# A recurrent layer gated by a mixture of experts: tiles of 128 instead of 256 tokens, with the blocks of one tile spread over eight slots

## The chip, the cores and the metric

The kernel runs on the 8 cores of one Trainium2 chip. Each core takes one of the 8 sequences (2048 tokens of 1024 features); nothing is exchanged between cores. The metric is the device time of the slowest core in microseconds. The profile is one execution, taken on the slowest of its cores, core 5.

## The reference

The reference, cut to one layer, for one sequence:

```python
xn = layernorm(x)                                  # 2048 x 1024
s  = recurrent(xn)                                 # second-order linear recurrence over the tokens, 256 states, 2 channels
# experts: 16, each with gate and up 1024 -> 1408 and down 1408 -> 1024
scores = sigmoid(xn @ gate_w.T)                    # the best 2 of 4 groups, then the best 4 experts of a token
y  = sum over the 4 experts e of a token: w[e] * (silu(xn @ gate[e].T) * (xn @ up[e].T)) @ down[e].T
y += (silu(xn @ shared_gate.T) * (xn @ shared_up.T)) @ shared_down.T     # shared, inner size 2 x 1408
out = x + s * silu(y)
```

The shared part is computed as two further experts, over all tokens: one ahead of the routed experts and one behind them.

## The kernel before, in words

**Ahead of the experts.** 16 tiles of 128 tokens are normalised on VectorE (L896 to L912), turned on TensorE (L546), and the gate's scores are computed in fp32 (L532). The normalised tokens go to DRAM as `xn`.

**Steps.** The experts are then computed in 63 steps `n` of 256 tokens (two halves of 128): 8 steps with the first shared expert (`N0 = 8`), 47 routed steps (`NR = 47`), and 8 with the second shared expert. The tokens of an expert fill whole steps; 47 steps are enough for any routing, and those that a routing leaves over run all the same. One step is, on TensorE:

- `turn_x` (L561): 2 x 8 transposes of `xt` (128 tokens) into `ps_t`; VectorE copies them to `xgT` (L1248).
- `gate_up(n, j)`, j = 0 to 5 (L579): two inner blocks of 128 (one for j = 5), gate into `ps_g`, up into `ps_u`. Each matmul has a 128x128 piece of the weights as its stationary operand and 256 tokens as its moving columns. 22 (11 inner blocks, gate and up) x 8 = 176 matmuls of 256 columns. ScalarE takes the silu of `ps_g` into `sil` (L773), VectorE multiplies by `ps_u` into `act` (`times_up`, L1242). There are two buffers each of `ps_g`, `ps_u` and `sil`.
- `down(n - 1, t)` (L602): the product of `act` with the down weights, of the step before, for each half t of 128 tokens: 2 x 2 x 11 matmuls of 512 columns into the two `ps_y`. ScalarE copies these to `ysb` (L780), SyncE stores them.

**Weights.** One expert's weights (33792 columns of bf16 in `wset`) are in four blocks: three of gate and up and one of down. They are in SBUF once. GpSimd loads each block of the next expert (fp32 in DRAM, cast by the DMA; L487) when the last matmul of the step before that reads the block has ended. For a step of the same expert the same indirect DMAs are issued with an index out of bounds, and move nothing.

**Beside the steps.** In the first steps VectorE works on the routing between its `times_up` (`some(first, SIDE)` and the like: small steps of a few instructions each), and TensorE multiplies by `B` (L654). From step 11 the recurrence runs in 16 chunks, 2 steps each, in three places of a step (`place`, `recur`; L627, L631, L635 on TensorE). In the last 8 steps VectorE adds up the output: `add_pair` (L1341, 4 of a tile: the gathered routed results `yk`), `add_shared` (L1349), `times_s` (L1355), `plus_x` (L1359).

**Order.** All of it is written out by hand: every engine runs its list in program order and waits on semaphores.

## Time and profile before

| | us |
|---|---|
| median of 3 runs | 2280.19 (2268.57 to 2283.22) |
| the profiled execution | 2268.6 |
| its span on core 5, the slowest (others 2233.4 to 2255.6) | 2267.0 |
| TensorE matmuls busy | 2101.1 (93% of the span) |
| TensorE weight loads busy | 1585.5 (70%) |
| VectorE, ScalarE, GpSimd busy | 782.9, 426.4, 597.4 |

Busy time of matmuls is the time in which at least one is under way. Their ends are modelled and neighbours overlap, so the mean of one (274 ns) is not the distance from one to the next; that distance is read from the starts in the order of time. The time of the run is 1.6 us over the span.

### The profile page before, as it was taken

How to read it: one execution, taken by the hardware profiler on the slowest of the kernel's cores; microseconds unless marked ns; L12 is line 12 of the kernel's file. 1: busy time of each engine (PE TensorE's matmuls, PEld its weight loads, DVE VectorE, ACT ScalarE, POOL GpSimd, SP SyncE). 2: the span in 40 equal slices, each digit the busy share in tenths (PEclk: the TensorE clock that was granted, in tenths of full speed). 3: DMA queues.
4: the chain of work that ended last, by engine and by line, in shares of the span. 5: the costliest groups of instructions: out<-in, count | busy, mean ns of one | idle time of the engine just before them, and what ended most of it. 6: DMA issues, size and time to landing. Idle time of an engine off the chain costs nothing.

```text
span 2267.0 us, 40239 instructions; the slowest of 8 cores (2233.4 to 2267.0 us)
## 1 busy us (share of the span) xinstructions
PE 2101.1 (93%) x16109; PEld 1585.5 (70%) x16109; DVE 782.9 (35%) x1522; ACT 426.4 (19%) x742; POOL 597.4 (26%) x605
## 2 busy tenths in 40 slices
PE   4799999788999999999999999999989999979997
PEld 4777677566777777777777776776767677746774
DVE  4433643411333333233233233323211111117777
ACT  3412111111111111111111111111111111211111
POOL 1000000232233323323333332332323333213331
PEclk9999999898999999999999999999999999989999
DMA  8911223985894949599937699847568412597886
GB/s 230 169 52 43 71 64 78 186 154 121 173 183 125 192 115 178 128 177 192 207 94 177 128 197 203 165 107 162 124 127 167 87 50 66 113 243 254 276 270 234
DMA packets 125911, 344.60 MB, mean 152 GB/s; under 512 B 50208, under 2 KB 51360, under 8 KB 109600
## 3 DMA queue, kind: packets, MB, share of 16 engines
q0 software_dynamic: 81808, 216.19, 50.0%
q1 hardware_dynamic: 43920, 125.84, 16.0%
q8 instruction: 131, 2.15, 0.4%
q14 instruction: 52, 0.43, 0.1%
HBM read 957.34 MB, written 78.64 MB: 457 GB/s over the span
## 4 chain that ended last, share of the span: by engine, by line
PE 74%; DMA 14%; DVE 5%; issue 2%; ACT 2%; another core or an unknown queue 1%; POOL 1%; DVEq 0%; ACTq 0%; SPq 0%; POOLq 0%
PE ps_y L602 24%; PE ps_u L579 22%; PE ps_g L579 21%; DMA wset<-w,ldidx 8%; DMA xn<-xnb 3%; PE ps_t L561 2%; DMA xt<-xn,idx_tok 1%; PE ps_s L654 1%; DVE act L1242 1%; ACT sil L773 1%; DMA yk<-ys,slot_i 1%; POOL wset L487 1%; PE ps_s L635 1%; DVE acc L1341 1%
## 5 line engine op out<-in xcount | busy, mean ns | idle before, releaser
L579 PE MATMUL ps_g<-xgT,wset 128*128 128x256 bf16 x5544 | 723.1, 274 | 32.7 <-DVE act L1242 26.1
L579 PE MATMUL ps_u<-xgT,wset 128*128 128x256 bf16 x5544 | 722.8, 274 | 0.7 <-issue 0.6
L487 POOL DMA_INDIRECT wset<-w,ldidx x423 | 422.4, 998 | 1078.7 <-PE ps_u L579 561.9
L602 PE MATMUL ps_y<-wset,act 128*128 128x512 bf16 x2772 | 632.8, 385 | 52.4 <-DMA wset<-w,ldidx 24.0
L579 PEld LDWEIGHTS ps_g<-xgT,wset 128*128 128x128 bf16 x5544 | 538.2, 98 | 116.1 <-issue 47.0
L579 PEld LDWEIGHTS ps_u<-xgT,wset 128*128 128x128 bf16 x5544 | 544.5, 98 | 65.7 <-issue 0.9
L1242 DVE TENSOR_TENSOR act<-sil,ps_u 128x512 bf16<-128x512 f32 x378 | 241.1, 643 | 972.3 <-ACT sil L773 901.8
L602 PEld LDWEIGHTS ps_y<-wset,act 128*128 128x128 bf16 x2772 | 270.6, 99 | 365.6 <-issue 74.7
L773 ACT ACTIVATE sil<-ps_g 128x512 f32<-128x512 f32 x378 | 209.6, 561 | 1187.7 <-PE ps_u L579 1038.2
L780 ACT ACTIVATE ysb<-ps_y 128x512 f32<-128x512 f32 x220 | 131.4, 597 | 465.8 <-PE ps_y L602 452.4
L1248 DVE COPY xgT<-ps_t 128x1024 bf16<-128x1024 bf16 x126 | 87.0, 691 | 354.2 <-PE ps_t L561 351.3
L465 POOL DMA_INDIRECT xt<-xn,idx_tok x94 | 90.7, 965 | 333.0 <-DVE idx_tok L1091 307.9
L519 POOL DMA_INDIRECT yk<-ys,slot_i x64 | 72.5, 1132 | 167.2 <-DVE acc L1349 135.8
L561 PEld LDWEIGHTS ps_t<-cb_sb,xt 128*128 128x128 bf16 x1008 | 67.0, 99 | 57.4 <-issue 31.2
L561 PE MATMUL ps_t<-cb_sb,xt 128*128 128x128 bf16 x1008 | 78.0, 221 | 26.0 <-DVE xgT L1248 22.4
L1341 DVE SCALAR_TENSOR_TENSOR acc<-yk,wts,acc 128x1024 f32<-128x1024 f32 x64 | 82.0, 1282 | 27.4 <-DMA yk<-ys,slot_i 24.5
L532 PEld LDWEIGHTS ps_y<-cf_sb,xn_f 128*128 128x128 f32 x256 | 56.4, 333 | 4.3 <-issue 4.3
L532 PE MATMUL ps_y<-cf_sb,xn_f 128*128 128x16 f32 x256 | 55.2, 367 | 3.8 <-ACT xn_f L761 3.8
L546 PE MATMUL ps_g<-cf_sb,xs 128*128 128x128 f32 x64 | 15.5, 424 | 40.0 <-DVE xs L912 40.0
L546 PEld LDWEIGHTS ps_g<-cf_sb,xs 128*128 128x128 f32 x64 | 12.7, 226 | 40.3 <-issue 40.3
L1264 DVE TENSOR_TENSOR G<-W,bu_in 128x512 f32<-128x512 f32 x64 | 39.9, 683 | 0.0
L631 PE MATMUL ps_s<-cf_sb,G 128*128 128x128 f32 x256 | 34.0, 275 | 0.0
(201 smaller groups left out, 700.1 us busy)
## 6 DMA issues: line engine op xcount, KB each, us to landing
ys<-ysb SPq DMA_DIRECT2D x94, 512.0 KB
wset<-w POOLq DMA_DIRECT2D x14, 1024.0 KB, 31.3
xs<-x SPq DMA_DIRECT2D x16, 512.0 KB, 14.3
xt<-xn SPq DMA_DIRECT2D x32, 256.0 KB, 5.7
y<-ysb SPq DMA_DIRECT2D x16, 512.0 KB
acc<-y SPq DMA_DIRECT2D x16, 512.0 KB
xo<-x SPq DMA_DIRECT2D x16, 512.0 KB, 4.9
out<-xo SPq DMA_DIRECT2D x16, 512.0 KB, 5.2
```

What stands on the lines that cost most here:

```text
L465: gpsimd.indirect_dma_start(out=xt[m % 4][:, :], out_offset=None, in_=xn_d[:, :], in_offset=bass.IndirectOffsetOnAxis(ap=idx_tok[:, m - M0 ...
L487: gpsimd.indirect_dma_start(out=dst, out_offset=None, in_=w_d[b][j][:, :], in_offset=bass.IndirectOffsetOnAxis(ap=ldidx[:, n - N0:n - N0 + ...
L519: gpsimd.indirect_dma_start(out=yk[t % 2][k][:, :], out_offset=None, in_=ys_d[:, :], in_offset=bass.IndirectOffsetOnAxis(ap=slot_i[:, c:c ...
L532: t = tensor.matmul(ps_y[0][:, tt * 16:(tt + 1) * 16], xn_f[tt % 2][:, hc * 128:(hc + 1) * 128], cf[:, CF["gwT"] + hc * 16:CF["gwT"] + (hc ...
L561: t = tensor.transpose(ps_t[:, hc * 128:(hc + 1) * 128], xt[m % 4][:, hc * 128:(hc + 1) * 128], identb)
L579: ins = tensor.matmul(ps[k % 2][:, q * 256:(q + 1) * 256], wset[:, o:o + 128], xgT[n % 2][:, hc * 256:(hc + 1) * 256], start=(hc == 0), st ...
L602: ins = tensor.matmul(ps_y[h][:, :], act[n % 2][:, ic * 256 + t * 128:ic * 256 + (t + 1) * 128], wset[:, o:o + 512], start=(ic == 0), stop ...
L773: scalar.activation(sil[k % 2][:, 0:w], ps_g[k % 2][:, 0:w], AF.Silu).then_inc(s_sil, 1)
L780: scalar.activation(ysb[m % 4][:, h * 512:(h + 1) * 512], ps_y[h][:, :], AF.Copy).then_inc(s_yev, 1)
L1242: vector.tensor_mul(act[n % 2][:, j * 512:j * 512 + w], sil[k % 2][:, 0:w], ps_u[k % 2][:, 0:w]).then_inc(s_m, 1)
L1248: vector.tensor_copy(bass.AP(xgT[m // 2 % 2], (m % 2) * 128, [[2 * H, 128], [256, HC], [1, 128]]), ps_t.ap().rearrange("p (h c) -> p h c", ...
L1341: done(vector.scalar_tensor_tensor(acc[t % 2][:, :], yk[t % 2][k][:, :], wts[:, c:c + 1], acc[t % 2][:, :], ALU.mult, ALU.add))
```

## The change

Tiles of 128 tokens: 16 with the first shared expert (`M0`), 79 routed (`NR`), 16 with the second shared one (`MT` = 111 in all). Time is cut in slots `s`. In slot s the six blocks of gate and up work on six different tiles, block j on tile s - j, and the halves h = 0 and 1 of the down product on tiles s - 6 and s - 7. A block's matmuls have 128 moving columns; gate and up of a block share one PSUM bank (`ps_gu[k % 4]`), with four in turn. The weights are in eight blocks (six of gate and up, two of down), each loaded between its use by one tile and by the next. `act` and `xgT` have 8 buffers, `ysb` 3, `acc` 4. The turned tokens of the first shared pass are stored (`xT`) and read back for the second, which needs no transposes. The recurrence takes a chunk in 3 slots, with its first product on 4 matmuls in place of 8. The small arithmetic on the recurrence's parameters goes from the start of VectorE's list in between the tiles of the layernorm. In the output `add_shared` comes ahead of `add_pair`. The core of the diff:

```diff
-N0 = 8
-NR = 47
+M0 = 16
+NR = 79
+NP = 6
+BW = (256, 256, 256, 256, 256, 128)
+AH0, AH1 = 6, 7
...
+            def gate_up(m, j):
+                k, w = GU_NO[m, j], BW[j]
+                if m == 0 or M0 <= m <= M1:
+                    tensor.wait_ge(*loaded(m, j))
...
+                if k >= 4:
+
+                    tensor.wait_ge(s_m, k - 3)
+                for g in range(2):
+                    for q in range(w // 128):
                         for hc in range(HC):
+                            o = PO[j] + (2 * hc + g) * w + q * 128
                             ins = tensor.matmul(
+                                ps_gu[k % 4][:, g * 256 + q * 128:g * 256 + (q + 1) * 128],
                                 wset[:, o:o + 128],
+                                xgT[m % XR][:, hc * 128:(hc + 1) * 128],
...
+            for s in range(NS):
+                gate_up(s, 0)
+                down(s - AH0, 0)
+                gate_up(s - 1, 1)
+                place(s, 0)
+                gate_up(s - 2, 2)
+                if s + 1 < M1:
+                    turn_x(s + 1)
+                down(s - AH1, 1)
+                gate_up(s - 3, 3)
+                gate_up(s - 4, 4)
+                gate_up(s - 5, 5)
+                place(s, 1)
...
+            def load_block(m, b):
+                if b < NP:
+                    gpsimd.wait_ge(s_gu, GU_NO[m - 1, b] + 1)
                 else:
+                    gpsimd.wait_ge(s_d, DN_NO[m - 1, b - NP] + 1)
...
+            for s in range(NS + 2):
+                t = s - M1
+                if times_up(s, 0):
+                    aside(s)
+                times_s(t - AH1 - 1)
+                add_shared(t - AH0, 0)
+                if times_up(s - 1, 1):
+                    aside(s)
+                plus_x(t - AH1 - 1)
+                place(s, 0)
+                if times_up(s - 2, 2):
+                    aside(s)
+                if s + 1 < M1:
+                    out_x(s + 1)
+                if times_up(s - 3, 3):
+                    aside(s)
+                add_shared(t - AH1, 1)
+                add_pair(t - AH1, 0)
+                if times_up(s - 4, 4):
+                    aside(s)
+                add_pair(t - AH1, 1)
+                if times_up(s - 5, 5):
+                    aside(s)
+                add_pair(t - AH1, 2)
+                add_pair(t - AH1, 3)
+                place(s, 1)
```

TensorE before, in a routed step: both halves of the down product of the step before stand between the second and the third block.

```order
L602 MATMUL ps_y<-wset,act_52 128x512 x22
L561 MATMUL ps_t<-cb_sb,xt_44 128x128 x8
L602 MATMUL ps_y<-wset,act_52 128x512 x22
L561 MATMUL ps_t<-cb_sb,xt_45 128x128 x8
L579 MATMUL ps_g<-xgT_49,wset 128x256 x8
L579 MATMUL ps_u<-xgT_49,wset 128x256 x8
L579 MATMUL ps_g<-xgT_49,wset 128x256 x8
L579 MATMUL ps_u<-xgT_49,wset 128x256 x8
```

TensorE now, one whole slot of the routed stage (L608 is gate and up, L632 down, L586 the transposes, L662 the recurrence); each row of `x32` is one block of 256 inner columns, gate and up, of another tile:

```order
L608 MATMUL ps_g<-xgT_48,wset 128x128 x32
L632 MATMUL ps_y<-wset,act_184 128x512 x11
L608 MATMUL ps_u<-xgT_55,wset 128x128 x32
L662 MATMUL ps_s<-C_bf,x2b 128x512 x4
L608 MATMUL ps_u<-xgT_54,wset 128x128 x32
L586 MATMUL ps_t<-cb_sb,xt_45 128x128 x8
L632 MATMUL ps_y<-wset,act_183 128x512 x11
L608 MATMUL ps_g<-xgT_53,wset 128x128 x32
L608 MATMUL ps_g<-xgT_52,wset 128x128 x32
L608 MATMUL ps_u<-xgT_51,wset 128x128 x16
```

Gate and up have half as many columns to a matmul, and the halves of down stand apart. The down product of a tile (act_184) stands one block (x32) behind that tile's last gate and up block, which ended the slot before.

GpSimd before, one routed step of 256 tokens:

```order
L487 DMA wset<-w_0,ldidx 128x4096
L487 DMA wset<-w_1,ldidx 128x4096
L487 DMA wset<-w_0,ldidx 128x4096
L487 DMA wset<-w_1,ldidx 128x4096
L487 DMA wset<-w_2,ldidx 128x3072
L487 DMA wset<-w_0,ldidx 128x4096
L487 DMA wset<-w_1,ldidx 128x4096
L465 DMA xt_44<-xn,idx_tok 128x1024
L465 DMA xt_45<-xn,idx_tok 128x1024
L487 DMA wset<-w_0,ldidx 128x4096
L487 DMA wset<-w_1,ldidx 128x2048
```

GpSimd now, one slot of 128 tokens:

```order
L511 DMA wset<-w_0,ldidx 128x4096 x2
L511 DMA wset<-w_1,ldidx 128x1536
L511 DMA wset<-w_0,ldidx 128x4096 x3
L511 DMA wset<-w_1,ldidx 128x1536
L511 DMA wset<-w_0,ldidx 128x4096 x2
L511 DMA wset<-w_0,ldidx 128x2048
L486 DMA xt_45<-xn,idx_tok 128x1024
```

The list goes from 11 DMAs to 256 tokens to 11 DMAs to 128 tokens, and the blocks of one expert are asked for over eight slots instead of over one and a half steps.

VectorE before, in the last stage, ends the sum of a tile with `add_shared`, and has all four `add_pair` ahead of it:

```order
L1341 SCALAR_TENSOR_TENSOR acc_187<-yk_0_178,wts,acc_187 128x1024
L1341 SCALAR_TENSOR_TENSOR acc_187<-yk_1_179,wts,acc_187 128x1024
L1341 SCALAR_TENSOR_TENSOR acc_187<-yk_2_180,wts,acc_187 128x1024
L1248 COPY xgT_48<-ps_t 128x8x128
L1341 SCALAR_TENSOR_TENSOR acc_187<-yk_3_181,wts,acc_187 128x1024
L1349 TENSOR_TENSOR acc_187<-acc_187,ps_y 128x512 x2
```

VectorE now, in the last stage, from block 3's `times_up` on (L1318 is `times_up`, L1412 `add_pair`, L1427 `add_shared`, L1435 `times_s`):

```order
L1318 TENSOR_TENSOR act_183<-sil_178,ps_g 128x256
L1427 TENSOR_TENSOR acc_200<-acc_200,ps_y 128x512
L1412 SCALAR_TENSOR_TENSOR acc_200<-yk_0_190,wts,acc_200 128x1024
L1318 TENSOR_TENSOR act_182<-sil_179,ps_g 128x256
L1412 SCALAR_TENSOR_TENSOR acc_200<-yk_1_191,wts,acc_200 128x1024
L1318 TENSOR_TENSOR act_189<-sil_180,ps_u 128x128
L1412 SCALAR_TENSOR_TENSOR acc_200<-yk_2_192,wts,acc_200 128x1024
L1412 SCALAR_TENSOR_TENSOR acc_200<-yk_3_193,wts,acc_200 128x1024
L1318 TENSOR_TENSOR act_187<-sil_181,ps_u 128x256
L1435 TENSOR_TENSOR sg_204<-sg_204,sf_206 128x1024
```

The last block's `times_up` (128x128) now has two `add_pair` close ahead of it.

## Rows read from the trace of the kernel before

**Rows 1.** Three stages: busy time and count by engine, granted clock, DMA share, GB/s.

```profile
129.20:394.00 264.80, 255.90 (x1977) 188.02 (x1978) 116.11 (x405) 51.74 (x88) 4.02 (x4) 0.99 0.21 59
394.00:1970.00 1576.00, 1500.61 (x11735) 1124.28 (x11733) 435.22 (x803) 278.42 (x503) 510.05 (x515) 0.98 0.70 146
1970.00:2267.00 297.00, 260.91 (x2002) 190.94 (x2000) 178.77 (x194) 47.56 (x72) 77.25 (x72) 0.96 0.84 253
```

**Rows 2.** Matmuls by form: busy us, mean ns of one, idle before and its releasers.

```profile
L579 PE MATMUL ps_g<-xgT,wset 128*128 128x256 bf16 x5544 | 723.1, 274 | 32.7 <-DVE act L1242 26.1 <-DMA wset<-w,ldidx 5.6 <-DVE xgT L1248 0.9
L602 PE MATMUL ps_y<-wset,act 128*128 128x512 bf16 x2772 | 632.8, 385 | 52.4 <-DMA wset<-w,ldidx 24.0 <-DVE acc L1349 14.2 <-DMA wset<-w 7.0
L561 PE MATMUL ps_t<-cb_sb,xt 128*128 128x128 bf16 x1008 | 78.0, 221 | 26.0 <-DVE xgT L1248 22.4 <-DMA xt<-xn,idx_tok 3.5
L627 PE MATMUL ps_s<-cf_sb,G 128*128 128x1 f32 x256 | 29.5, 245 | 0.0
```

**Rows 3.** TensorE in order of time: start, us under way, group.

```profile
206.86 4.91 PE L602 MATMUL ps_y<-wset,act 128*128 128x512 bf16 x22
211.60 0.61 PE L561 MATMUL ps_t<-cb_sb,xt 128*128 128x128 bf16 x8
212.05 1.04 PE L579 MATMUL ps_g<-xgT,wset 128*128 128x256 bf16 x8
...
219.04 1.89 PE L654 MATMUL ps_s<-B_bf,xgT 128*128 128x512 bf16 x8
...
234.83 1.12 PE L667 MATMUL ps_s<-sel,cb_sb 128*128 128x256 bf16 x16
235.81 4.91 PE L602 MATMUL ps_y<-wset,act 128*128 128x512 bf16 x22
```

**Rows 4.** The same view, at the product that places the tokens.

```profile
303.95 2.78 PE L677 MATMUL ps_s<-tokh,rowh 128*128 128x188 bf16 x32
306.57 4.91 PE L602 MATMUL ps_y<-wset,act 128*128 128x512 bf16 x22
```

**Rows 5.** VectorE and ScalarE at the start, in order of time.

```profile
18.10 2.35 DVE L896 TENSOR_REDUCE mean<-xs 128x1 f32<-128x1024 f32 x2 [0.17 <-DVE zim L891]
```

```profile
13.83 1.04 ACT L736 ACTIVATE junk<-xs 128x1024 bf16<-128x1024 f32 x1
```

**Rows 6.** Stretches in which weights load, columns as in rows 1.

```profile
495.00:535.00 40.00, 26.88 (x202) 20.66 (x200) 6.96 (x11) 4.56 (x8) 10.86 (x11) 0.85 1.02 191
610.00:650.00 40.00, 38.48 (x299) 28.42 (x297) 11.63 (x24) 7.33 (x15) 10.85 (x11) 1.00 0.99 184
870.00:900.00 30.00, 29.09 (x243) 23.11 (x241) 6.96 (x14) 5.04 (x9) 9.35 (x10) 1.00 1.03 198
```

**Rows 7.** VectorE, ScalarE and GpSimd groups by form.

```profile
L1242 DVE TENSOR_TENSOR act<-sil,ps_u 128x256 bf16<-128x256 f32 x63 | 26.4, 418 | 37.1 <-ACT sil L773 34.8 <-DVE sg L1355 1.6 <-DVE dA L1170 0.3
L1341 DVE SCALAR_TENSOR_TENSOR acc<-yk,wts,acc 128x1024 f32<-128x1024 f32 x64 | 82.0, 1282 | 27.4 <-DMA yk<-ys,slot_i 24.5
L1349 DVE TENSOR_TENSOR acc<-acc,ps_y 128x512 f32<-128x512 f32 x32 | 20.6, 684 | 2.8 <-DVE acc L1341 2.6 <-issue 0.2
L1355 DVE TENSOR_TENSOR sg<-sg,sf 128x1024 f32<-128x1024 f32 x16 | 19.5, 1219 | 0.0
L1070 DVE TENSOR_SCALAR tokh<-cb_sb,hif,cf_sb 128x94 bf16<-128x94 bf16 x64 | 19.5, 305 | 0.0
L1067 DVE TENSOR_SCALAR rowh<-cb_sb,lof 128x128 bf16<-128x128 bf16 x64 | 15.8, 246 | 4.6 <-PE ps_s L677 4.6
L1074 DVE TENSOR_SCALAR tokh<-cb_sb,hif 128x94 bf16<-128x94 bf16 x64 | 15.5, 242 | 0.0
```

```profile
L773 ACT ACTIVATE sil<-ps_g 128x256 f32<-128x256 f32 x63 | 24.1, 382 | 55.0 <-PE ps_u L579 45.9 <-remote 7.4 <-DVE act L1242 1.7
```

```profile
L487 POOL DMA_INDIRECT wset<-w,ldidx x423 | 422.4, 998 | 1078.7 <-PE ps_u L579 561.9 <-PE ps_y L602 414.7 <-issue 93.3
```

More of the change, by code:

```diff
@@ L121, in build_nc @@
     xt = [R.put(f"xt{i}", H, BF16) for i in range(4)]
-    xgT = [R.put(f"xgT{i}", 2 * H, BF16) for i in range(2)]
-    sil = [R.put(f"sil{i}", 512, F32) for i in range(2)]
     X15 = R.pos
-    act = [R.put(f"act{i}", 2 * I_E, BF16) for i in range(2)]
-    ysb0 = R.put("ysb0", H, F32)
+    xgT = [R.put(f"xgT{i}", H, BF16) for i in range(XR)]
+    ysb = [R.put(f"ysb{i}", H, F32) for i in range(3)]
     cf = R.put("cf_sb", NCF, F32)
@@ L155, in build_nc @@
     Dbc = R.put("Dbc", H, F32)
[L156 removed]
+    W = R.put("W", 3 * 256, F32)
     Pq = R.put("Pq", 4 * 129, F32)
@@ L242, in build_nc @@
     s_bust = sem("s_bust")
-    s_yst = [sem(f"s_yst{i}") for i in range(4)]
+    s_yst = [sem(f"s_yst{i}") for i in range(3)]
     s_buld = sem("s_buld")
@@ new lines, in _ @@
+                if M1 <= s + 2 < MT:
+                    m = s + 2
+                    if m == M1:
+                        for i in range(XR):
+                            sync.wait_ge(s_xTst[i], 16 * (M0 // XR))
+                    sync.wait_ge(s_gu, GU_NO[m - XR, NP - 1] + 1)
+                    sync.dma_start(out=xgT[m % XR][:, :],
+                                   in_=xT_d[(m - M1) * 128:(m - M1 + 1) * 128, :]
+                                   ).then_inc(s_xTld[m % XR], 16)
+                ci, st = divmod(s - CH0, 3)
@@ L451, in _ @@
                 gpsimd.wait_ge(s_x[g], 32)
-            for b in range(4):
+            for b in range(8):
                 for j, (o, w) in enumerate(SUB[b]):
@@ L510, in _ @@
                     ).then_inc(s_cld, 16)
-            for m in range(M1 - 4, M1):
+            for m in range(M1 - 3, M1):
                 gpsimd.wait_ge(*y_stored(m))
@@ L833, in _ @@
+            for s in range(NS + 1):
+                silu(s, 0)
+                out_gate(s - M1 - AH1 - 1)
+                out_y(s - AH0, 0)
+                silu(s - 1, 1)
+                if s < M0:
+                    out_bu(s)
+                silu(s - 2, 2)
+                out_y(s - AH1, 1)
+                silu(s - 3, 3)
+                out_x2(s)
+                silu(s - 4, 4)
+                silu(s - 5, 5)
         @block.vector
@@ L894, in add_up, with some, rest @@
+            def some(gen, n):
+                for _ in range(n):
+                    if next(gen, 0) == 0:
+                        return
+            def rest(gen):
+                for _ in gen:
+                    pass
+            prm_0, prm_1, prm_2 = steps_of(0), steps_of(1), steps_of(2)
             def add_up(tt):
@@ L1394, in beside_down, with place @@
-            def beside_down(n):
-                if n < PF:
-                    some(first, SIDE2)
-                elif PF <= n < TS:
-                    some(later, SIDE2)
-                elif n == TS:
+                elif PF < s <= TS[0]:
+                    some(later, SIDE)
+                elif TS[0] < s <= TS[1]:
+                    some(second, SIDE)
+                elif TS[1] < s < WS:
+                    some(powers, SIDE)
+            def place(s, i):
+                if s == PF and i == 0:
+                    rest(first)
+                elif s == TS[0] and i == 1:
@@ new lines, in _ @@
+            for s in range(NS + 2):
+                t = s - M1
[23 more added lines that the diff above has]
+                place(s, 1)
@@ L1484 @@
     c0 = 0
-    for b, w in enumerate(CW + (H,)):
-        if b < 3:
+    for b in range(NP + 2):
+        if b < NP:
+            w = BW[b]
             gu = np.stack([g_all[:, :, c0:c0 + w], u_all[:, :, c0:c0 + w]], axis=2)
```

777 lines of the change are left out of this document (367 added, 410 removed).

## The prediction

> **What bounds the kernel now.** I read the stages first [rows 1], then the matmuls by form [rows 2], then single stretches of TensorE in order of time [rows 3, 4]. In the 1576 us of the routed stage matmuls are under way for 1500.6 us, in the first shared stage for 255.9 of 264.8: TensorE is the bound, and its waits are short. What it waits for is in the second half of the rows by form [rows 2]: 36.6 us for weights (24.0 + 5.6 + 7.0), 26.1 for `act`, 22.4 for `xgT`, 14.2 for `acc`. The stages also show a granted clock of 0.96 to 0.99: behind a long wait part of the work runs at 1.2 GHz (0.85 over 40 us with 13 us of waits [rows 6]). I put that at some 30 us in all, an estimate: over 2267 us a mean of 0.98 is about 80 us at the lower level, of which the waits themselves are about half.
>
> Busy time says nothing of what one matmul costs; the distance of starts does [rows 3]. Down: 206.86 to 211.60 for 22 matmuls of 512 columns, 215.5 ns each. Gate and up: 212.05 to 219.04 for 64 of 256 columns, 109.2 ns each. Transposes: 211.60 to 212.05 for 8 of 128 columns, 56 ns each. All follow the columns at 2.4 GHz (213, 107, 53 ns) plus 2 to 3 ns, and each has a weight load of its own.
>
> **The change, part by part.** All sums are against the profiled execution, 2268.6 us (span 2267.0).
>
> *Gate and up.* Before 63 x 176 = 11088 matmuls at 109.2 ns: 1210.8 us. Now 111 x 176 = 19536 of 128 columns. No row shows a long train of these. The nearest is the train of 8 transposes, the same columns with a new stationary operand each, at 56 ns: 1094.0 us, so -116.8. From below, 53.3 ns (the columns alone) gives 1041. From above, the longest train with few columns is 32 matmuls of 188 columns in 2.62 us (303.95 to 306.57), 81.9 ns each [rows 4]; if that were a floor of the pair of load and matmul and not its columns, gate and up would take 1600. But 188 columns alone are 78.3 ns, and 16 matmuls of 256 down to 16 columns (136 on average, 56.7 ns) took 0.98 us, 61 ns each [rows 3], so a load does not cost 80. I take 56. Every ns more costs 19.5 us.
>
> The Trainium skill, "TensorE: Matmul & The Clock Gate", section "Back-to-back issue gap", states for a stream of pairs of load and matmul about 81 ns at 128 columns and about 131 ns at 512. The trace disagrees at 512 (215.5 ns) and for its 8 transposes at 128 (56 ns); no row shows 176 of them behind each other. By that page gate and up would take 1582 us.
>
> *Down.* 2772 matmuls become 2442, at 215.5 ns: -71.1. *Transposes.* 126 groups of 0.45 us become 95, since the second shared pass reads `xT` back: -13.9. *First product of the recurrence.* 256 become 128 [rows 2]: 29.5/2 = -14.7. These four make -216.5.
>
> *Start.* The first sum over x starts at 18.10, behind the parameters, while ScalarE reads the same x at 13.83 [rows 5]. The small operations now lie between tiles; -4 (0 to -5, since TensorE waits for VectorE there).
>
> *Weights.* A block used to be asked for when its last use ended, and had about one step of 29.6 us, but all four of an expert (33792 x 128 x 2 B = 8.65 MB) were asked for within it. Now each has a slot less its own matmuls, about 13 us, and eight slots share an expert. A slot is 176 x 0.056 + 22 x 0.2155 + 0.45 = 15.05 us, and some 16.5 with the recurrence. The mean expert has 2048 x 4/16 = 512 tokens, so most have 4 or 5 tiles. With 4, 4 slots must move 8.65 MB, and 4 x (0.52 of results + 0.26 of tokens + 0.26 for the recurrence) = 4.2 MB: 12.8 MB in 66 us, 194 GB/s. When the DMA engines are full they move 184 to 198 [rows 6]. With 5 tiles it is 167. So the DMA is no longer well covered: slots in which a down half (1.44 MB) and a gate block (1.05 MB) load together need 3.5 MB, 18.5 us. I count 4 us for each of 7 experts of 4 tiles and 2 for the others: 45 us, plus 10 at the low clock. Bounds: 10 us (all hidden) and 150 (every such slot waits its 2 us and the lost clock comes on top, or the transfers bunch). Against 36.6 + 30 before: -12. GpSimd's 10 issues of weights and one gather take 11 x 1.0 = 11 us of a slot of 15 [rows 7] and are hidden, with 4 us to spare.
>
> *VectorE between gate and down.* The down half of a tile stands one block (32 x 56 = 1.8 us) behind that tile's last block of gate and up (0.9 us). From block 4's end to that point are 2.7 us. In it VectorE must do `times_up` 4 and 5 (0.42 each [rows 7], silu 0.38 ahead and some 0.4 us of hand-over) and whatever stands between them. In the routing slots that is 4 small steps: 2 us of them make TensorE wait 1 us a slot, the token steps (0.305 + 0.246 + 0.242 = 0.79 each [rows 7], 3.2 in all) 2 to 3. About 20 us over the first 16 slots, with the slots in which VectorE has 24 token steps (19 us) of its own. The filling of the pipeline costs 5, the recurrence's long VectorE place 10. 35 us, against 48.5 (26.1 + 22.4) now: -13.
>
> *Last stage.* VectorE has 6 x 0.42 + 4 x 1.28 + 2 x 0.68 + 2 x 1.22 = 11.4 us a slot [rows 7], 12.7 with its own waits, under the 14.6 of TensorE. One `add_pair` between blocks 4 and 5 makes down wait 0.8 us a slot: 11. The first gathers follow the last routed store with about one slot to land, where VectorE waited 24.5 before [rows 7]: 10. In the last seven slots TensorE's work falls from 14.6 to 2.4 us while VectorE's stays at 10 to 11: 15. 36 us, against 14.2: +22. Other waits (3.5 for tokens, rest) fall by 7, and the very last tile has four `add_pair` behind its last matmul where before there were also four: +2.
>
> *Sum:* 2268.6 - 216.5 - 4 - 12 - 13 + 22 - 7 + 2 = 2040. The median of the runs is 11.6 us over the profiled execution, which gives 2052; the matmul distance rounds up by 0.4 ns (8 us). Forecast: **2045 us**.
>
> **Rivals.**
>
> *A floor under the pair of load and matmul (slower).* TensorE's list has twice the instructions to a column. If a long train can't be fed at 56 ns, every slot is longer. The place is L608, all 19536. The 8 transposes come behind 22 long matmuls, during which the next instructions can be made ready, so they don't show what a long train does; that speaks for it. Against it: nothing waits in the row of 32 beyond its columns. The point from which it decides: 2280 - 2045 = 235 us, 235/19.536 = 12 ns, so a distance of 68 ns. At 81.9 ns the time is 2045 + 506 = 2550. The page's rule above gives 2533 by the same sum. A milder form, 60 to 64 ns, gives 2120 to 2200.
>
> *The DMA becomes the bound of the routed stage.* For: 194 GB/s asked, 184 to 198 to be had. Against: 5-tile experts leave slack, and slots past the last real tile load nothing. Upper bound of the term: +95, 2140; with more clock lost 2180.
>
> *The change doesn't save its columns.* Were the waits on VectorE between blocks 4, 5 and down to hold through the whole kernel (2 us in each of 111 slots), 220 us would come back and the time stay at about 2265. For: the distance is only 2.7 us. Against: in the routed slots nothing stands between these two `times_up`, and 0.42 + 0.38 + 0.4 fit.
>
> **How the numbers follow.** Forecast as reasoned, 1980 to 2110: 0.68. DMA-bound, 2110 to 2180: 0.11. Mild floor, 2100 to 2200: 0.06. Floor of 68 ns or more, 2290 to 2550: 0.10. VectorE takes it back, 2230 to 2290: 0.05. The range of 1985 to 2190 leaves out the last two and the best few per cent. 1% is 23 us, about what a measurement of this kernel can tell. Faster by over 1%: 0.86; within 1%: 0.03; slower: 0.11.
>
> **What the profile after would show.** Blocks of L608 that start 1.8 us apart (32 at 56 ns); 2.6 us would be the floor. Transposes and down as before. Slots of 15.0 us where no recurrence runs. Waits of down for `act` of 1 to 3 us in the first 16 slots and under 1 us in the last stage. Waits of L608 and L632 for weights of 2 to 4 us in one or two slots of an expert, with the DMA share near 1. The last stage would end with TensorE half idle. I would be wrong if the matmul distance is over 60 ns, if the clock falls while TensorE is busy, or if the waits for weights sum to over 100 us.

## The result, and the profile after

The change made the kernel slower. The median is 2354.0 us (ten runs, 2312.3 to 2562.7) against 2279.6 for the kernel before in the same comparison (ten runs, 2268.0 to 2322.2); the ratio is 1.0226, with a 95% interval of 1.0163 to 1.029. Some executions of both kernels are longer on one half of the cores at a lower clock; the ratio leaves them out. So it is slower by more than 1.6%; whether by 2% the interval leaves open. The forecast was 2045, its range ended at 2190.

The profiled execution took 2328.0 us. First the cores (us from the first to the last instruction, granted clock). Before, the eight lay between 2233.4 and 2267.0; now they differ by 143:

```profile
core 0: 2183.5 us, clock 0.959
core 1: 2188.3 us, clock 0.939
...
core 5: 2326.1 us, clock 0.944
core 6: 2268.4 us, clock 0.947
core 7: 2317.1 us, clock 0.965
```

All cores have the same list of instructions. So what costs 143 us more on core 5 than on core 0 lies neither in the columns nor in the order. The stages of core 5 (columns as in [rows 1]):

```profile
129.00:400.00 271.00, 253.58 (x3348) 206.26 (x3347) 143.97 (x514) 58.38 (x132) 11.00 (x11) 0.99 0.26 77
400.00:2000.00 1600.00, 1379.08 (x16891) 1081.73 (x16889) 392.41 (x876) 271.64 (x670) 845.69 (x847) 0.97 0.68 137
2000.00:2326.00 326.00, 263.09 (x3201) 199.34 (x3199) 175.26 (x224) 56.55 (x120) 92.95 (x86) 0.94 0.73 228
```

In [rows 1] the routed stage had 75 us without a matmul under way (1576.0 less 1500.6); now it has 221. GpSimd (the fifth pair) went from 510 to 846 us. The groups by form, to be held against [rows 2] and GpSimd's row of [rows 7]:

```profile
L608 PE MATMUL ps_g<-xgT,wset 128*128 128x128 bf16 x9808 | 618.6, 221 | 86.5 <-issue 70.1 <-DMA wset<-w,ldidx 10.0 <-DVE xgT L1330 3.3
L608 PE MATMUL ps_u<-xgT,wset 128*128 128x128 bf16 x9728 | 613.5, 221 | 88.8 <-issue 57.0 <-DMA wset<-w,ldidx 24.0 <-DVE xgT L1330 6.7
L632 PE MATMUL ps_y<-wset,act 128*128 128x512 bf16 x2442 | 601.9, 396 | 73.8 <-DVE act L1318 35.5 <-issue 17.1 <-DMA wset<-w,ldidx 9.5
```

```profile
L511 POOL DMA_INDIRECT wset<-w,ldidx x790 | 792.8, 1004 | 834.5 <-PE ps_y L632 254.8 <-PE ps_u L608 188.6 <-issue 152.4
```

The new releaser is `issue`: TensorE waited, and for nothing that the profile shows. [Rows 2] show none of it. Is it the distance of matmuls, the first rival? TensorE in order of time, as in [rows 3]:

```profile
418.35 2.53 PE L632 MATMUL ps_y<-wset,act 128*128 128x512 bf16 x11 [0.29 <-DVE act L1318]
420.72 3.74 PE L608 MATMUL ps_g<-xgT,wset 128*128 128x128 bf16 x64
424.29 0.61 PE L586 MATMUL ps_t<-cb_sb,xt 128*128 128x128 bf16 x8
```

From 420.72 to 424.29 are 64 matmuls: 55.8 ns each, in a long row. There is no floor. The same view 1320 us later:

```profile
1742.84 1.11 PE L608 MATMUL ps_u<-xgT,wset 128*128 128x128 bf16 x17
1744.29 0.22 PE L608 MATMUL ps_u<-xgT,wset 128*128 128x128 bf16 x1 [0.34 <-issue]
...
1745.74 0.33 PE L608 MATMUL ps_g<-xgT,wset 128*128 128x128 bf16 x3 [1.19 <-issue]
1746.52 0.22 PE L608 MATMUL ps_g<-xgT,wset 128*128 128x128 bf16 x1 [0.44 <-issue]
1747.37 1.85 PE L608 MATMUL ps_g<-xgT,wset 128*128 128x128 bf16 x30 [0.63 <-issue]
```

and GpSimd in the same stretch:

```profile
1742.42 0.99 POOL L511 DMA_INDIRECT wset<-w,ldidx  x1 [0.27 <-issue]
1743.68 0.99 POOL L511 DMA_INDIRECT wset<-w,ldidx  x1 [0.27 <-issue]
1745.31 0.99 POOL L511 DMA_INDIRECT wset<-w,ldidx  x1 [0.64 <-issue]
1748.34 0.99 POOL L511 DMA_INDIRECT wset<-w,ldidx  x1 [2.05 <-PE ps_g L608]
```

In the middle of a block, where no semaphore is waited for, TensorE stops four times, for 0.34 to 1.19 us, and the first three of these issues follow the ones before them by 0.27, 0.27 and 0.64 us. I call these stops of TensorE **stalls** below, and sum them from the starts in the trace: neighbouring matmuls of gate and up more than 2.2 usual distances apart, less the usual distance. For cores 0 to 7 the sums are 15, 27, 95, 72, 154, 190, 161 and 193 us; before they were 4 to 15. Such a sum also holds the gaps at which the later matmul waits for a semaphore. Without these gaps it is 0 us on cores 0 and 1 and 73, 57, 124, 152, 129 and 167 us on cores 2 to 7; before it was 0 to 1. So a sum of up to some 35 us in the runs below can be all semaphores. Almost all of it lies in the routed stage.

Core 0, which hardly stalls, waits for what the prediction spoke of (TensorE's waits: us in total, times, longest):

```profile
PE ps_y L632 <- DMA wset<-w,ldidx: 71.7, 25, 7.1
PE ps_y L632 <- DVE act L1318: 44.3, 21, 5.4
PE ps_g L608 <- DMA wset<-w,ldidx: 39.8, 16, 4.4
...
PE ps_u L608 <- DMA wset<-w,ldidx: 26.0, 12, 5.5
```

137.5 us for routed weights, where [rows 2] have 36.6 and I expected 45 plus lost clock; over 100 was one of the prediction's own signs of being wrong. So two things are to be explained: the bytes, on every core, and the stalls, on some.

### The profile page after: what moved, and what is told of

The parts are those of the page before. It is cut to its first block, busy times and chain, and to the rows that moved or that the text cites. A ratio compares the mean times of both kernels' runs of the same rounds, so it can differ in the third digit from the quotient of the medians.

```text
span 2326.1 us, 58611 instructions; the slowest of 8 cores (2183.5 to 2326.1 us)
## 1 busy us (share of the span) xinstructions
PE 1979.7 (85%) x23849; PEld 1569.9 (67%) x23849; DVE 763.9 (33%) x1734; ACT 437.8 (19%) x1002; POOL 956.3 (41%) x959
## 4 chain that ended last, share of the span: by engine, by line
PE 60%; DMA 19%; issue 11%; DVE 4%; POOL 4%; another core or an unknown queue 1%; ACT 1%; DVEq 0%; SPq 0%; ACTq 0%; POOLq 0%
PE ps_y L632 19%; PE ps_u L608 18%; PE ps_g L608 17%; DMA wset<-w,ldidx 14%; POOL wset L511 3%; DMA xn<-xnb 3%; PE ps_t L586 2%; DVE acc L1412 1%; DMA wset<-w 1%; PE ps_s L680 1%; PE ps_s L662 1%; PE ps_s L658 1%; PE ps_y L557 1%; DVE act L1318 1%
## 5 line engine op out<-in xcount | busy, mean ns | idle before, releaser
L511 POOL DMA_INDIRECT wset<-w,ldidx x790 | 792.8, 1004 | 834.5 <-PE ps_y L632 254.8
L608 PE MATMUL ps_g<-xgT,wset 128*128 128x128 bf16 x9808 | 618.6, 221 | 86.5 <-issue 70.1
L608 PE MATMUL ps_u<-xgT,wset 128*128 128x128 bf16 x9728 | 613.5, 221 | 88.8 <-issue 57.0
L608 PEld LDWEIGHTS ps_g<-xgT,wset 128*128 128x128 bf16 x9808 | 578.0, 99 | 139.9 <-issue 107.9
L608 PEld LDWEIGHTS ps_u<-xgT,wset 128*128 128x128 bf16 x9728 | 574.4, 99 | 140.0 <-issue 110.9
L632 PE MATMUL ps_y<-wset,act 128*128 128x512 bf16 x2442 | 601.9, 396 | 73.8 <-DVE act L1318 35.5
L632 PEld LDWEIGHTS ps_y<-wset,act 128*128 128x128 bf16 x2442 | 236.4, 101 | 346.7 <-issue 133.3
L1318 DVE TENSOR_TENSOR act<-sil,ps_u 128x128 bf16<-128x128 f32 (+1 forms) x332 | 132.0, 398 | 697.5 <-ACT sil L794 616.9
L1318 DVE TENSOR_TENSOR act<-sil,ps_g 128x256 bf16<-128x256 f32 x334 | 132.8, 398 | 665.4 <-ACT sil L794 598.1
L794 ACT ACTIVATE sil<-ps_g 128x256 f32<-128x256 f32 x334 | 122.1, 366 | 697.8 <-remote 353.4
L794 ACT ACTIVATE sil<-ps_u 128x128 f32<-128x128 f32 (+1 forms) x332 | 121.4, 366 | 699.9 <-remote 345.7
L586 PE MATMUL ps_t<-cb_sb,xt 128*128 128x128 bf16 x760 | 66.6, 226 | 25.3 <-issue 25.2
L1412 DVE SCALAR_TENSOR_TENSOR acc<-yk,wts,acc 128x1024 f32<-128x1024 f32 x64 | 82.0, 1282 | 5.3 <-DVE acc L1427 2.6
L586 PEld LDWEIGHTS ps_t<-cb_sb,xt 128*128 128x128 bf16 x760 | 49.7, 101 | 34.8 <-issue 33.9
```

Source lines behind the costliest of these rows:

```text
L511: gpsimd.indirect_dma_start(out=dst, out_offset=None, in_=w_d[b][j][:, :], in_offset=bass.IndirectOffsetOnAxis(ap=ldidx[:, m - M0:m - M0 + ...
L586: t = tensor.transpose(ps_t[:, hc * 128:(hc + 1) * 128], xt[m % 4][:, hc * 128:(hc + 1) * 128], identb)
L608: ins = tensor.matmul(ps_gu[k % 4][:, g * 256 + q * 128:g * 256 + (q + 1) * 128], wset[:, o:o + 128], xgT[m % XR][:, hc * 128:(hc + 1) * 128],
L632: ins = tensor.matmul(ps_y[h][:, :], act[m % AR][:, ic * 128:(ic + 1) * 128], wset[:, o:o + 512], start=(ic == 0), stop=(ic == IC - 1))
L794: scalar.activation(sil[k % 4][:, 0:w], ps_gu[k % 4][:, 0:w], AF.Silu).then_inc(s_sil, 1)
L1318: vector.tensor_mul(act[m % AR][:, j * 256:j * 256 + w], sil[k % 4][:, 0:w], ps_gu[k % 4][:, 256:256 + w]).then_inc(s_m, 1)
```

## The experiments

They ran in five groups, each on a chip of its own, with the kernel before beside it. In groups one to three the kernel before had 2280.9, 2279.9 and 2307.8 us, in four and five 2295.8 and 2330.5. All change the kernel after, except where the text says otherwise.

**Group 1: without loads, with plain loads, the instruction rate, nothing but issues.** The first leaves out the 790 routed loads:

```diff
-                if not M0 <= m <= M1:
+                if m != M1:
                     return
```

> The changed kernel without the weight loads of the 79 routed tiles (790 indirect DMAs left out; the routed tiles compute with the first shared expert's weights; the second shared expert is still loaded). In the changed kernel TensorE stands still in the middle of blocks, without a semaphore wait: 127 us of waits on issue in gate and up on core 5, 100 on core 4, none on core 0. Theory S (supply: TensorE needs twice the instructions per time, and their fetches share the DMA engines with the weights): with the engines free the stalls go, issue waits under 10 us on every core, weight waits gone, longest core 2030 to 2080. Rival R (a limit of TensorE or of its instruction stream by itself): the stalls stay at 100 us or more on cores 4 to 7, longest core 2180 to 2230.

Measured: 2011.4 us, all cores within 24 us, stalls of 2 to 13. Core 1 over the part of the routed stage where now nothing loads:

```profile
400.00:1690.00 1290.00, 1290.00 (x17227) 1064.11 (x17225) 398.06 (x885) 285.08 (x683) 70.70 (x77) 1.00 0.21 64
```

TensorE is never idle, at 2.4 GHz throughout. The terms on columns hold. The second puts 160 plain loads at every fifth tile, the bytes of 16 experts:

```diff
-                    gpsimd.indirect_dma_start(...)
+                    x = 128 * ((m - M0) // 5 + 1)
+                    gpsimd.dma_start(out=dst, in_=w_d[b][j][x:x + 128, :])
```

> The changed kernel with the weights of 16 experts loaded by plain DMAs at every fifth routed tile, 160 DMAs that all move data, in place of 790 indirect ones of which some 630 move nothing (the routing's own expert borders are left out, so tokens meet other experts' weights). The bytes are the same 8.65 MB an expert. Theory S-bytes (the stalls come from real weight traffic): issue waits of gate and up stay near 100 us or more on core 5. Rival G (they come from GpSimd's stream of indirect DMAs, the skipped ones too): under 20 us, and the longest core falls to 2100 to 2150.

Measured: 2198.5, cores even (2159.9 to 2197.1), stalls of 16 to 35. So the bytes cost 187 us. The stalls went as Rival G says; its time, 2100 to 2150, put too little down for the bytes. The other 156 us, to 2354, fall to what this run leaves out: 630 of the issues, and that the rest are indirect. The third is the kernel *before*, each matmul of gate and up split into two of 128 columns, everything else left:

```diff
+                      for t in range(2):
+                            a = t * 128
-                                ps[k % 2][:, q * 256:(q + 1) * 256],
+                                ps[k % 2][:, q * 256 + a:q * 256 + a + 128],
```

> The kernel before with each gate and up matmul of 256 columns cut into two of 128, each with its own weight load: TensorE's instructions go from 32218 to 54394, nothing else changes. By columns alone gate and up go from 11088 x 109.2 = 1211 to 22176 x 55.8 = 1237 us: +26 us, 2305. Theory S: the mid-block stalls appear here too on cores 4 to 7, 100 us or more, longest core 2380 to 2450. Rival G (indirect DMAs, 423 here instead of 790): stalls of 50 us or less, 2300 to 2340.

Measured: 2486.6. Not by the distance, though; the cores:

```profile
core 1: 2485.0 us, clock 0.947
...
core 6: 2278.6 us, clock 0.959
```

Core 6, with 1 us of stalls, took 26 us more than the same core in the kernel before on that chip (2252.3), and 26 is what two matmuls of 128 columns (2 x 55.8 ns) for one of 256 (109.2) add up to. Core 1 has 237 us of stalls, far over the 50 that Rival G allowed. With half as many columns to an instruction, 423 indirect DMAs do to the kernel before what 790 do to the one after. The fourth keeps all 790 and makes every index too large, so that none moves a byte:

```diff
-            last_row = gpsimd.to_reg(NO * 128 - 1)
+            last_row = gpsimd.to_reg(0)
```

> The changed kernel with the bound of the indirect weight loads set so that all 790 are out of bounds: GpSimd issues them all, no weights move (routed tiles compute with the first shared expert's weights). Theory S with bytes as the load: no mid-block stalls, issue waits under 10 us, 2030 to 2080. Rival G: stalls of 100 us or more on cores 4 to 7 remain, 2180 or more.

Measured: 2493.8, slower than with the bytes. Core 1 took 2492.2 us with 298 of stalls, cores 4 to 7 took 1982.7 to 1995.5 with 2 each. Core 1's waits:

```profile
PE ps_g L608 <- issue: 128.9, 195, 2.2
PE ps_u L608 <- issue: 102.4, 157, 2.2
PE ps_t L586 <- issue: 58.3, 67, 1.5
```

Here the transposes stop as well (58.3 us), which the 298 does not count. An indirect DMA that moves nothing is not free, and its price isn't paid in full DMA engines: their share on core 1 from 400 to 2000 was 0.16, where the kernel after has 0.68. Theory S, with bytes as the load, has fallen.

**Group 2: branches, and the kind of issue.** GpSimd reads a tile's first index and issues the load only if there is a new expert, else a plain DMA of one row of 64 B:

```diff
+                gpsimd.reg_load(r_new, ldidx[0:1, m - M0:m - M0 + 1])
+                with gpsimd.If_lt(r_new, NO * 128):
+                    issue()
+                with gpsimd.Else():
+                    for j in range(NSUB[b]):
+                        gpsimd.dma_start(out=jk_d[q:q + 1, :], in_=w_d[b][j][0:1, 0:16])
```

> The kernel after, in which GpSimd reads the first index of a tile and branches: where the tile has a new expert it issues the indirect load as before, else one plain DMA of a single 64 B row, with the same semaphore count. The same bytes of weights move at the same tiles (about 160 indirect DMAs instead of 790, the other 630 become tiny plain ones). Theory A (what stalls TensorE is the indirect DMA, above all the one whose rows are all out of bounds): mid-block stalls fall from 15-193 us a core to under 40, time 2180 to 2220, like the 160 plain loads at 2198. Theory B (any DMA that GpSimd issues stalls it, by the issue): stalls stay, 2300 to 2360. Theory C (the stalls are those of the weights' bytes in the DMA engines): unchanged, 2300 to 2360.

Measured: 2693.5 (2674.3 to 2715.5), ratio 1.179 [1.169, 1.188]. A clear miss of all three theories. Two rows of GpSimd on core 3 show why it proves nothing about them:

```profile
L531 POOL DMA_DIRECT2D jk<-w x630 | 316.4, 504 | 1218.4 <-issue 576.8 <-PE ps_y L648 330.0 <-PE ps_u L624 171.2
L515 POOL DMA_INDIRECT wset<-w,ldidx x160 | 166.4, 1040 | 260.4 <-issue 182.5 <-PE ps_u L624 55.4 <-PE ps_g L624 17.2
```

The branches add `issue` to GpSimd's own list, 576.8 + 182.5 us over 624 branches, 1.2 us each. GpSimd fell behind, loads were asked for late, and TensorE waited 432 us for them. The same branch in the kernel *before*:

> The kernel before with the same branch (423 indirect loads, of which only those of a new expert are still issued). Its mid-block stalls are only 4 to 15 us a core, its waits for weights 37 us: theory A and B both give 2260 to 2285, within 1% of before. So if the branch in the kernel after gives 2200, it beats both.

Measured: 2725.6 (2615.7 to 2777.3), missed in the same way: on core 3 `issue` is 1148 us of GpSimd's idle time, over 184 branches, so 6.2 us each. A branch has no one price here. Next, 790 plain DMAs of 128 rows of 8 B, from DRAM to DRAM, in place of the loads:

```diff
-                    gpsimd.indirect_dma_start(...)
+                    gpsimd.dma_start(out=jk_d[q:q + 128, :], in_=w_d[b][j][0:128, 0:2])
```

> The kernel after in which each of the 790 indirect loads is a plain DMA of 128 rows of 8 B from DRAM to DRAM: as many issues and as many small descriptors as with all loads skipped, but none indirect; the routed tiles all use the weights of the first one (output is not the reference's). Theory A (indirect): no stalls on any core, 2000 to 2030. Theory B (any 790 DMAs with 128 small descriptors): some cores over 2200, the slowest 2300 to 2500 as with all loads skipped (2494).

Measured: 2229.6, stalls of 50 to 101 on all cores. Neither theory gave this, and the chain of waits shows a cost of its own: 17% of it are these DMAs (from 400 to 1800 on core 1 the DMA engines were 59% busy at 57 GB/s). Inconclusive; group 3 does it better. And 790 skipped indirect DMAs over 16 partitions instead of 128:

```diff
-                        out=dst, ... ap=ldidx[:, m - M0:m - M0 + 1], axis=0),
+                        out=dst[0:16, :], ... ap=ldidx[0:16, m - M0:m - M0 + 1], axis=0),
```

> All 790 indirect loads skipped (every index out of bounds, output is not the reference's), each over 16 partitions instead of 128: as many issues, an eighth of the descriptors. If the stall goes with the issue: 2350 to 2500 again. If it goes with the descriptors or with GpSimd's time on them (1.0 us each at 128 rows): 2010 to 2070.

Measured: 2299.1, stalls of 179 to 205 on cores 0 to 3 and 2 to 3 on the others. An eighth of the rows, still two thirds of the stalls: the price is on the issue more than on its rows (the 2350 expected for a price on the issue alone was missed by 51).

**Group 3: the same bytes, plain and indirect.** 790 plain DMAs of 128 rows of 16 columns into the weight blocks:

```diff
-                    gpsimd.indirect_dma_start(...)
+                    gpsimd.dma_start(out=dst[:, 0:16], in_=w_d[b][j][0:128, 0:16])
```

> The kernel after in which each of the 790 indirect loads is a plain DMA of 128 rows of 16 columns (32 B) into the same block of weights; the rest of the block keeps the first tile's weights (output is not the reference's). Theory A (the indirect DMA stalls TensorE's short matmuls): mid-block stalls as without loads, 2 to 13 us a core, 2000 to 2040. Theory B (any DMA issued by GpSimd): 100 us and more of short stalls on some cores, 2150 to 2400.

and the same, but indirect, all indices in bounds:

```diff
-                        out=dst, out_offset=None, in_=w_d[b][j][:, :],
-                            ap=ldidx[:, m - M0:m - M0 + 1], axis=0),
+                        out=dst[:, 0:16], out_offset=None, in_=jk_d[:, :],
+                            ap=ldidx[:, 0:1], axis=0),
```

> The same 790 transfers of 128 rows of 16 columns, but as indirect DMAs whose indices are all in bounds, from a table of 16 columns (output is not the reference's). Theory A in its narrow form (only rows out of bounds stall): like the plain ones, 2000 to 2040. Theory A in its wide form (any indirect DMA, by its 1 us of work on GpSimd): 180 to 300 us of stalls on some cores, 2200 to 2500, like the skipped ones (2299 with 16 rows, 2494 with 128).

Measured: 2004.4 and 2341.3. The cores of the plain one:

```profile
core 1: 2001.8 us, clock 0.988
...
core 5: 1988.1 us, clock 0.962
```

and of the indirect one:

```profile
core 1: 2338.1 us, clock 0.965
...
core 5: 1989.3 us, clock 0.988
```

Stalls on core 1: 13 and 221 us. Place, number, rows and columns are the same; what differs is the kind, and the table that is read (the weights themselves, or a small copy of 16 columns). On core 5 neither stalls. So it is any indirect DMA, not only one that skips its rows. The third run loads at every eighth tile instead of every fifth (the 5 of the plain loads becomes 8), and so parts the bytes from how they bunch:

> Plain loads as in the run with one every fifth tile (2198), but at every eighth: 10 experts instead of 16, 1.6 times fewer bytes. The eight blocks of an expert are asked for in eight different slots (gate and up blocks 0 to 5, then the halves of down). With five tiles an expert two slots of five carry a down half beside a gate and up block of the next expert, with eight no slot carries two. Theory D (the cost of bytes is that of slots with two blocks, 2.5 MB of weights in about 13 us): waits for weights fall from 152 us to under 30, time 2030 to 2060. Theory E (each byte costs, by contention or a lower clock): 10/16 of the 187 us over the run without loads stay, 2110 to 2140.

Measured: 2021.5 for the profiled execution. The other two took 2195.3 and 2228.9, on cores 0 to 3, while their cores 4 to 7 took 1997.2 to 2022.1. TensorE's waits on core 6 with a load every fifth tile:

```profile
PE ps_y L629 <- DMA wset<-w: 70.6, 21, 6.1
PE ps_u L605 <- DMA wset<-w: 48.3, 13, 11.3
PE ps_y L629 <- DVE act L1315: 39.9, 21, 3.7
PE ps_g L568 <- DVE xs L974: 35.8, 7, 16.3
PE ps_g L605 <- DMA wset<-w: 33.2, 11, 4.6
```

and on core 1 with one every eighth:

```profile
PE ps_y L629 <- DVE act L1315: 35.9, 20, 5.4
PE ps_g L568 <- DVE xs L974: 35.2, 7, 16.2
PE ps_y L629 <- DMA wset<-w: 12.5, 7, 5.2
```

152.1 us against 12.5 in these rows, for 16 and 10 experts. Over the eight cores all waits for weights are 117 to 152 us with a load every fifth tile and 13 to 26 with one every eighth. A price per byte would have left 95 of the 152. The waits are those of slots that carry two blocks: with eight blocks in eight slots and five tiles an expert, three slots of five carry a block of the old expert and one of the new. The last run of the group makes each down half one DMA of 5632 columns, not 4096 and 1536:

```diff
-SUB = [[(o, min(4096, n - o)) for o in range(0, n, 4096)] for _, n in BLK]
+SUB = [[(o, min(5632, n - o)) for o in range(0, n, 5632)] for _, n in BLK]
```

> The kernel after with each weight block in one indirect DMA (rows of 5632 columns for the down halves instead of 4096 and 1536): 632 issues instead of 790, same bytes, correct output. If the stalls go with the issues they fall by a fifth, 30 us of 150: 2310 to 2340, ratio to before 1.010 to 1.025. If they go with rows or bytes: no change, 2345 to 2365.

Measured: 2253.4 (2222.7 to 2358.2) where 2310 to 2340 was expected. Since the stalling cores differ between chips, it was run again beside the kernel after.

**Group 4: on one chip.**

> The kernel after itself, unchanged, on the same chip as the next run, since the cores that stall and the depth of the stalls differ from chip to chip. As before: 2310 to 2355, ratio 1.015 to 1.03, with 100 to 200 us of mid-block stalls on four of the eight cores.

> The kernel after with one indirect DMA per weight block (632 instead of 790), on the same chip as the kernel after. If stalls go with the number of issues, a fifth less: 20 to 40 us under the run beside it. If the wide rows of the down halves also shorten the waits for weights (two DMAs less in each tile, each landing later than the one before): 60 to 100 us under it, which would be 2250 and within 1.5% under the kernel before.

Measured: the kernel after 2361.3, ratio 1.0183 [1.0092, 1.0274]; with one DMA for each block 2253.6, ratio **0.9839 [0.9770, 0.9908]**, faster than both kernels. TensorE's waits on core 1, the kernel after:

```profile
PE ps_g L608 <- issue: 70.0, 116, 3.3
PE ps_u L608 <- issue: 67.5, 127, 1.2
...
PE ps_u L608 <- DMA wset<-w,ldidx: 28.6, 7, 13.1
```

and with one DMA for each block:

```profile
PE ps_u L608 <- DMA wset<-w,ldidx: 61.5, 19, 12.0
...
PE ps_y L632 <- DMA wset<-w,ldidx: 37.2, 19, 5.5
PE ps_g L608 <- issue: 19.3, 36, 2.7
...
PE ps_u L608 <- issue: 9.1, 22, 1.0
```

A fifth less issues took 69% of the stalls of core 1 (195 to 61 us); part of it came back as waits for routed weights (45 to 117 us), which the stalls had covered. The down halves' rows are also wider in this run, and it doesn't part that from the number. Then the 160 loads that move bytes, as indirect ones, without the other 630:

```diff
-                if not M0 <= m <= M1:
+                if not M0 <= m <= M1 or (m < M1 and (m - M0) % 5):
                     return
```

> The kernel after with indirect loads only at every fifth tile, all indices in bounds (all from the first routed expert, so the output is not the reference's): 160 indirect DMAs instead of 790, the same bytes; the 630 that move nothing are gone and nothing else. Theory A (stalls go with the number of indirect issues): 160/790 of them, 20 to 50 us on some cores, 2190 to 2240, near the 160 plain ones (2198). If indirect loads with bytes are themselves slower in the DMA engines: 2250 and more.

Measured: 2222.0 (2215.9 and 2228.2), stalls of 21 to 57. And GpSimd's own work, without a DMA:

```diff
-                    gpsimd.indirect_dma_start(...)
+                        gpsimd.wait_ge(s_pz, len(npz))
+                        npz.append(gpsimd.memset(pz[:, :], 0.0).then_inc(s_pz, 1))
```

> The kernel after without routed loads (2011), but GpSimd does at each of the 790 places a memset of 128 x 512 in fp32 with its semaphore (output is not the reference's). Rival: it is GpSimd's own work, not the DMA it issues, that stalls TensorE: 100 us and more of mid-block stalls on some cores, 2100 and more. Theory A: no stalls, 2000 to 2020.

Measured: 2008.6, stalls of 2 to 10. GpSimd at work doesn't stall TensorE, but a memset took 0.53 us and not the 1.00 of an indirect DMA.

**Group 5: count or place.** Three DMAs for block 0 and one for each down half, 790 again:

```diff
+SUB[0] = [(0, 1408), (1408, 1408), (2816, 1280)]
```

> One DMA for each down half, and three instead of one for gate and up block 0: 790 indirect DMAs in all again, as in the kernel after, and correct output. The stalls of the kernel after lie at two places of a slot: in the last third of the row of short matmuls that follows each down half (in the bins of 16 matmuls the sums are largest at matmuls 48 to 80 behind it), while GpSimd issues one indirect DMA behind the other. The block 0 DMAs are issued while a down half (long matmuls) runs. Theory F (a stock of instructions that TensorE has ahead runs out when a long row of short matmuls meets a long row of issues): as with one DMA per block, under 90 us of stalls on the worst core, ratio to before 0.98 to 0.995. Theory G (each indirect issue costs the same, wherever it stands): as the kernel after, 150 to 200 us of stalls on the worst cores, ratio 1.015 to 1.03.

Measured: 2353.2 at best (median of six 2414.5), where the best of before is 2282.7. In the profiled execution (2440.0) cores 4 to 7 have 157 to 245 us of stalls, the others 19 to 40; in the fastest one too cores 4 to 7 are the longer ones, 2300.9 to 2351.8 against 2206.2 to 2244.1. Theory F in the form in which I gave it has fallen: 790 issues cost as much at these places. The stalls did move, though. Behind a down half TensorE has a long row of short matmuls; by the position in that row, on the worst core:

```
matmul behind the down half     0-31   32-47   48-63   64-79   80-95   96 on
kernel after, core 5, us        24.8    12.4    48.9    83.6    17.4     0.3
three DMAs for block 0, core 5  20.2   151.9    47.8     0.8     6.1    15.6
```

The last run has 632 issues, with the gather and block 5's load behind block 0's:

```diff
+                load_block(s + 1, 0)
                 if M0 <= s + 2 < M1 and s >= M0:
                     gather(s + 2)
-                load_block(s + 1, 0)
+                load_block(s - 5, 5)
                 load_block(s + 1 - AH0, NP)
...
-                load_block(s - 4, 5)
```

> One DMA per weight block (632), and in GpSimd's list the gather and the load of block 5 stand behind the load of block 0, so that three issues fall under the long matmuls of down half 0 and two less into the row of short ones behind down half 1. Theory F: stalls of the worst cores fall from 60 to 10 to 35 us; the time is then set by the weights' waits, 2190 to 2230, ratio 0.96 to 0.975. Theory G (place is nothing): 2235 to 2255 like before this step, ratio 0.98 to 0.99. Against both: block 5 and the tokens are asked for some 4 us later, which may bring waits of its own of 10 to 20 us.

Measured: 2299.1, ratio 0.9984 [0.9928, 1.0040]; missed as well. Cores 4 to 7 have 73 to 97 us of stalls, and core 1 waits longer for weights that are now asked for later (200.7 us over these three rows):

```profile
PE ps_y L632 <- DMA wset<-w,ldidx: 96.8, 29, 5.3
PE ps_u L608 <- DMA wset<-w,ldidx: 68.4, 21, 10.5
...
PE ps_g L608 <- DMA wset<-w,ldidx: 35.5, 12, 5.6
```

**What the traces say together.** I sorted the short matmuls by how many indirect DMAs GpSimd had issued in a row (starts under 1.5 us apart) when they ran, up to 1.3 us behind the last start:

```
issues in a row                         0-2       3      4      5      6
after, core 5: matmuls                13705    1307    300
               stall, ns per matmul     6.0    58.9   78.6
three DMAs for block 0, core 5: matmuls 12575  1306    908    346    170
               stall, ns per matmul     7.6     4.1   12.9  191.9  300.3
```

The stall per matmul is largest behind the longest rows of issues. The number alone doesn't decide, though: rows of three and four cost 59 and 79 ns in the kernel after, 4 and 13 with three DMAs for block 0, and 0 and 2 with one DMA for each block (core 1); and 82 of the 183 us of the kernel after stand in the first column. So where a row of issues falls in a row of short matmuls counts too. A stock of instructions ahead of TensorE, which fills under the 215 ns matmuls and drains under the 56 ns ones while GpSimd issues, would fit; no run shows such a stock, and the last run, built on it, missed its forecast. The Trainium skill, "Runtime: NRT & Kernel Launch", section "Instruction fetch mechanics", says that an engine's instructions come in blocks of 16 KB over a DMA queue of their own and that crossing a block is mostly hidden. The trace agrees in that: 195 such packets of 16384 B on core 5, and only 31 of its 285 stalls have the end of one in them or within 0.2 us. With the packets' times shifted by 3 to 40 us it is 27 on average, so the stalls don't go with the ends of these packets.

## Why the prediction was wrong

*Gate and up, down, transposes, first product: right.* -216.5 was the sum. Gate and up ran at 55.8 ns where 56 was put down. Without loads the kernel took 2011.4; the sum without its 55 us for weights was 1985. No run parts the four terms further.

*Start: right.* The first sum over x began at 11.55 instead of 18.10 [rows 5]. Of these 6.5 us TensorE got 2.8: its first matmul of gate and up started at 126.5 instead of 129.3, where I had 4.

*VectorE between gate and down, and the last stage: right in kind.* Waits for `act` and `xgT` on core 0 are 44.3 + 6.7 + 3.7 = 54.7 us, those of the last stage included (27.5 on core 5). I had 35 + 36 = 71.

*Weights: the failed step of the sum.* "4 us for each of 7 experts of 4 tiles and 2 for the others: 45 us", with an upper bound of 150. The runs gave 187 (2198.5 - 2011.4) with plain loads and 205 (2215.9 - 2011.4, on two chips) with indirect ones, where before had 36.6 of waits. The mechanism stood in the prediction, with its own number, 18.5 us of transfer for a slot of 15. What I then did was to average: with five tiles "167" GB/s looked covered. But an expert's blocks change in eight consecutive slots whatever the number of tiles, so with five tiles two slots ask for 2.5 MB of weights (a down half and a gate and up block), one for 1.6 and two for 1.0. With 3.5 MB in 18.5 us against some 13, two such slots cost 11 us an expert and 16 experts 176: an estimate close to the 187 and 205 measured, and one that could be made from [rows 6] as they stood. The DMA-bound rival was right in place and too short: "+95" at most.

*GpSimd's issues: the failed cover.* "GpSimd's 10 issues of weights and one gather take 11 x 1.0 = 11 us of a slot of 15 [rows 7] and are hidden, with 4 us to spare." As time on GpSimd they are. But going from 423 to 790 indirect DMAs while TensorE takes twice the instructions to a column brought 154 to 193 us of stalls on cores 4 to 7 (124 to 167 without the semaphore gaps): 2354 less some 2200 with the same bytes and a fifth of the issues leaves about 150.

*The floor rival: right that a long row can't always be fed, wrong in how.* Its price was a longer distance everywhere. The distance is 55.8 ns; what comes are single stops, of 0.6 us in the median and 1.5 at most on core 5 (up to 2.4 in the run that moves nothing), on some cores only, and they come with GpSimd's indirect DMAs. The rule of the Trainium skill, "TensorE: Matmul & The Clock Gate", section "Back-to-back issue gap" (about 81 ns at 128 columns), does not hold here: the measurement decides. That the eight transposes "don't show what a long train does" was the right doubt, and I gave it 0.16. The cause was outside TensorE's list, in a row that I had read only for its own length.

*What the sum missed was not one term:* 1985 as reasoned without weights, 26 by which that was short, 187 to 205 for bytes and about 140 for stalls (the 143 us between the cores) make 2338 to 2356; 2354 was measured.

*Left open:* why some pairs of cores stall and others don't (cores 4 to 7 in two sets of runs, 0 to 3 in four), and what the indirect DMA takes from TensorE (the stock of instructions above is a guess). The memset of 0.53 us leaves a part of the doubt whether a full microsecond of other GpSimd work would do it; the plain DMA (0.54 us) has the same gap.

## What to carry to other kernels

Before a matmul is made shorter, count what then runs beside it: with twice the instructions a microsecond TensorE stopped for indirect DMAs of GpSimd that it hardly noticed before, even when they moved nothing; fewer and wider ones (632 for 790) took this kernel from 1.8% slower to 1.6% faster than before. When loads are staggered over slots, sum the bytes slot by slot, not over the whole group: slots that carry two blocks decide. And look at all cores: eight equal lists with 143 us between them point at something outside the lists.

## What the runs showed of the hardware

- Matmuls of 128 columns with a new weight load each run at 55.8 ns in rows of 64, and for 1290 us with no idle time at a granted clock of 1.00.
- 790 indirect DMAs that move nothing cost up to 480 us on a core (2492.2 against 2009.8 without them) and nothing on another of the same chip (1982.7). Plain DMAs of 128 rows of 16 columns into the weight blocks at the same places cost nothing (2001.8 against 2338.1 for indirect ones on the same core); 790 plain ones of 8 B a row from DRAM to DRAM did (2229.6, for a reason that stays open).
- A plain DMA occupied GpSimd for 0.54 us, an indirect one for 1.00, whether it moved 4096 columns, 16 or nothing, and for 0.89 over 16 partitions.
- Branches on a register in GpSimd's list left it idle for 1.2 us each in one kernel (759 us of `issue` over 624) and for 6.2 in the other (1148 over 184).
